# Late weights moved into the loop, row statistics in nine parts, and a selector built by additions

## The diff under test

It has four parts. The late weights (`woT`, `RWT`, `WVO`) are made behind the scores of steps 0 and 1, in bank 7, and the context of quad 1 is transposed behind the first scores of step 0. The statistics come in nine parts: batches 0 to 3 and 4 to 7 in the prologue with ScalarE's square roots, 8 to 23 in steps 0 to 2 (`EARLY`), and four batches in each of steps 3 to 12; their roots are now GpSimd's power -0.5 of 8 columns, seven times (`ROOTS`), and `scales` runs for 8, 16 and 32 columns in steps 4, 9 and 17. `pairsel` is made of two small selectors and one addition for each group, between the `expand_keys`; the owner marks and `build_lists` move behind the maxima of batch 0 and into iteration 4. The mask has a semaphore of its own, `QUANT` goes from 14 to 18, and SP's loads change order. Core of the diff:

```diff
-QUANT = 14
+QUANT = 18
+EARLY = (8, 13, 18, 24)
+ROOTS = {3: 8, 5: 16, 6: 24, 7: 32, 10: 40, 11: 48, 14: 56}
@@ SP
-            for c in range(3, XC):
-                load_x(c)
+            load_x(3)
+            load_x(4)
             load_ctxp(2)
             load_ctx(1, 1)
+            for c in range(5, XC):
+                load_x(c)
-                if q == 2:      # w1n;  w2n at q == 3
+                if q == 3:      # w1n;  w2n at q == 4
@@ GpSimd, prologue
-            for b in range(QB):
-                expand_keys(b)
-            step(nc.gpsimd.memset(pairsel[:], 0.0))
+            step(nc.gpsimd.memset(maskrow[:], 0.0))
+            step(nc.gpsimd.affine_select(out=maskrow[:], ...                  # [P, 77]
+            step(nc.gpsimd.memset(headpart[:], 0.0))
+            for part_ in range(PARTS):
+                step(nc.gpsimd.affine_select(out=headpart[:], ...             # [P, 16]
+            step(nc.gpsimd.memset(pairsel[:, :, 0:GH * SP]...[:, :, :, SK], 0.0))
+            step(nc.gpsimd.memset(pairsel[:, :, GH * SP:CC], 0.0))
+            expand_keys(0)
+            expand_keys(1)
             for g in range(G):
-                step(nc.gpsimd.affine_select(out=pairs, ...                   # once
-                for part_ in range(PARTS):
-                    step(nc.gpsimd.affine_select(out=pairs, ...
+                if g == 2:
+                    expand_keys(2)
+                step(nc.gpsimd.tensor_tensor(keys_of(pairsel[:, g]), maskrow[:]..., headpart[:, g * GH:(g + 1) * GH]..., ALU.add))
             pool.sem_inc(pairs_ready, 1)
-            for c in range(CH): ...  twelve tensor_copy of 117x4
+            expand_keys(3)
+            def mark_owners(): ...   six tensor_copy of 117x8
@@ GpSimd, loop
+            def inverse_roots(of, nth):
+                pool.wait_ge(var_ready, nth)
+                nc.gpsimd.tensor_tensor(rstd[:, of], ve[:, of], mhalf[:, 0:1].broadcast_to([P, of.stop - of.start]),
+                                        ALU.pow).then_inc(inv_ready, 1)
             for b in range(B + 1):
+                if b in ROOTS:
+                    inverse_roots(slice(ROOTS[b], ROOTS[b] + 8), 2 + ROOTS[b] // 8)
...
+                if 0 < b < B:
+                    add_bias(b)
                 if b < B:
-                    add_bias(b)
                     split_max(b)
                 if b == 0:
+                    add_bias(0)
+                    mark_owners()
+                if b == QB:
                     build_lists()
@@ VectorE, prologue
-            dve.wait_ge(qk_in, 16 * 3)
+            dve.wait_ge(qk_in, 16 * 2)
...
+            gather_stats(0, 4)
+            add_eps(slice(0, 4), 1)
+            dve.wait_ge(mask_in, 16)
...
-            gather_stats(0, FIRST)
-            add_eps(slice(0, FIRST), 1)
...
-            scales(slice(0, FIRST), 1)
+            scales(slice(0, 4), 1)
+            gather_stats(4, 8)
+            add_eps(slice(4, 8), 2)
...
+            scales(slice(4, 8), 2)
+            keep_late_weights(), keep_wvo(): the copies of bo, RWT, woT / WVO, now called in steps 0 / 1
@@ VectorE, loop, between take_max(t, 0) and take_max(t, 1)
-                if t < 4:
-                    gather_stats(FIRST * (2 * t + 1), min(FIRST * (2 * t + 3), B))
-                if t == 3:
-                    add_eps(slice(FIRST, B), 2)
+                if t < 3:
+                    gather_stats(EARLY[t], EARLY[t + 1])
+                if 3 <= t < 13:
+                    gather_stats(24 + 4 * (t - 3), 28 + 4 * (t - 3))
+                if t == 2:
+                    add_eps(slice(8, 16), 3)
+                    add_eps(slice(16, 24), 4)
+                if t in (4, 6, 8, 10, 12):
+                    add_eps(slice(16 + 4 * (t - 2), 24 + 4 * (t - 2)), 5 + (t - 4) // 2)
                 if t == 4:
-                    scales(slice(FIRST, B), 2)
+                    scales(slice(8, 16), 3)
+                if t == 9:
+                    scales(slice(16, 32), 4)
+                if t == 17:
+                    scales(slice(32, B), 5)
@@ ScalarE
-            roots_of(slice(0, FIRST), 1)
+            roots_of(slice(0, 4), 1)
...
+            roots_of(slice(4, 8), 2)                  # after make_xn(0, 1)
-                if t == 3:
-                    roots_of(slice(FIRST, B), 2)
@@ TensorE
-            keep_busy(4)
-            ... the late weights, transpose_ctx(1), keep_busy(2)
+            keep_busy(3)
+                if t == 0:
+                    transpose_ctx(1)                  # after scores(0, 0)
+                if t == 0:
+                    transpose_late_weights()          # after scores(0, 1)
+                if t == 1:
+                    multiply_late_weights()           # after scores(1, 1)
```

More of the change, by code:

```diff
@@ L91, in build @@
         pairsel = sb("pairsel", [P, G, CC], BF16)
+        maskrow = sb("maskrow", [P, SK], BF16)
+        headpart = sb("headpart", [P, H], BF16)
+        small_i = sb("small_i", [P, NE], I32)
         mask_i = sb("mask_i", [P, SK], I32)
@@ L381, in _ @@
-            pool.sem_inc(pairs_ready, 1)
-            for c in range(CH):
-                for i in (c, c + 1):
-                    for s in range(2):
-                        step(nc.gpsimd.tensor_copy(vm[:, s, c, :, SUM_AT[i]], own[:, c, i * HD:i * HD + 1].broadcast_to([CR, G])))
+            step(nc.gpsimd.memset(maskrow[:], 0.0))
+            step(nc.gpsimd.affine_select(out=maskrow[:], in_=maskrow[:], compare_op=ALU.not_equal, fill=1.0,
+                                         base=-MR, pattern=[[-1, SK]], channel_multiplier=1))
@@ new lines, in _ @@
+            step(nc.gpsimd.memset(headpart[:], 0.0))
+            for part_ in range(PARTS):
+                step(nc.gpsimd.affine_select(out=headpart[:], in_=headpart[:], compare_op=ALU.not_equal, fill=1.0,
+                                             base=-part_ * H, pattern=[[-1, H]], channel_multiplier=1))
+            step(nc.gpsimd.memset(pairsel[:, :, 0:GH * SP].rearrange("p g (i k) -> p g i k", k=SP)[:, :, :, SK], 0.0))
+            step(nc.gpsimd.memset(pairsel[:, :, GH * SP:CC], 0.0))
@@ new lines, in _, with mark_owners @@
+            expand_keys(0)
+            expand_keys(1)
+            for g in range(G):
+                if g == 2:
+                    expand_keys(2)
+                step(nc.gpsimd.tensor_tensor(keys_of(pairsel[:, g]), maskrow[:].unsqueeze(1).broadcast_to([P, GH, SK]),
+                                             headpart[:, g * GH:(g + 1) * GH].unsqueeze(2).broadcast_to([P, GH, SK]), ALU.add))
+            pool.sem_inc(pairs_ready, 1)
+            expand_keys(3)
+            def mark_owners():
+                for c in range(CH):
+                    for i in (c, c + 1):
+                        step(nc.gpsimd.tensor_copy(vm[:, :, c, :, SUM_AT[i]],
+                                                   own[:, c, i * HD:i * HD + 1].unsqueeze(2).broadcast_to([CR, 2, G])))
@@ L389, in build_lists @@
                                              pattern=[[1, P]], channel_multiplier=-1))
-                for i in range(E):
-                    step(nc.gpsimd.memset(rank[:, i:i + 1], float(E - i)))
-                for i in range(NE):
-                    step(nc.gpsimd.memset(region0[:, i:i + 1], float(i * REGION)))
+                step(nc.gpsimd.iota(small_i[:, 0:E], pattern=[[-1, E]], base=E, channel_multiplier=0))
+                step(nc.gpsimd.tensor_copy(rank[:], small_i[:, 0:E]))
+                step(nc.gpsimd.iota(small_i[:], pattern=[[REGION, NE]], base=0, channel_multiplier=0))
+                step(nc.gpsimd.tensor_copy(region0[:], small_i[:]))
                 step(nc.gpsimd.iota(num_i[:], pattern=[[1, NT]], base=0, channel_multiplier=0))
@@ L416, in add_bias @@
             def add_bias(b):
[L418 to L419 removed]
+                pool.wait_ge(bd_ready, 1)
                 pool.wait_ge(xn_ready, b // QB + 1)
@@ L529, in scales @@
             def scales(of, nth):
-                dve.wait_ge(sd_ready, nth)
-                step(nc.vector.reciprocal(rstd[:, of], sd[:, of]))
+                if nth <= 2:
+                    dve.wait_ge(sd_ready, nth)
+                    step(nc.vector.reciprocal(rstd[:, of], sd[:, of]))
+                else:
+                    dve.wait_ge(inv_ready, {3: 1, 4: 3, 5: 7}[nth])
                 step(nc.vector.tensor_tensor(sd[:, of], rstd[:, of], rstd[:, of], ALU.mult))
@@ L856, in _ @@
                 if name == "Wk":
-                    act.dma_start(mask_i[:], A["mask"][0, 0]).then_inc(qk_in, 16)
+                    act.dma_start(mask_i[:], A["mask"][0, 0]).then_inc(mask_in, 16)
             act.dma_start(wo_sb[:], A["Wo"][:, :]).then_inc(w_in, 16)
@@ L1189, in project @@
                 pe.wait_ge(oT_copied, b + 1)
+                if b == 0:
+                    pe.wait_ge(wvo_kept, 1)
                 if b < B - 1:
```

55 lines of the change are left out of this document (25 added, 30 removed).

## The computation

```python
n   = layernorm(x)                                   # statistics of every row of x
q   = heads(n) @ Wq.T;  k = heads(ctx) @ Wk.T;  v = heads(ctx) @ Wv.T
s   = softmax(where(mask == 0, -1e20, q @ k.T) / sqrt(8))
x   = x + tanh(g_xattn) * ((s @ v) @ Wo.T + bo)
h   = layernorm(layernorm(x)) * gamma + beta
p   = softmax(h @ router_w.T);  e = argmax(p)        # one of 8 experts
x   = x + tanh(g_ffn) * (shared(h) + max(p) * expert_e(h))   # two-layer, ternary weights
```

## Where the time went without the edit

| | us |
|---|---|
| median of 3 runs | 558.53 (557.37 to 559.1) |
| the profiled execution's own time | 557.49 |
| its span, first to last instruction | 555.7 |
| mean granted clock of TensorE | 0.945 of full |

### Profiler output for the unedited kernel

The page is one execution under the profiler, slowest core; times in us unless marked ns, Lnnn a source line. Parts: engine busy times, 40 slices in busy tenths (PEclk is TensorE's granted clock), DMA queues, the critical chain, the costliest instruction groups (busy, mean ns, idle before and its releaser), DMA issues.

```text
span 555.7 us, 19805 instructions
## 1 busy us (share of the span) xinstructions
PE 511.4 (92%) x6899; PEld 414.2 (75%) x6900; DVE 409.1 (74%) x1373; ACT 318.3 (57%) x750; POOL 377.6 (68%) x865
## 2 busy tenths in 40 slices
PE   3778999999999999999999999998898999999990
PEld 1346777877777777777777777776747999999990
DVE  3368666688898888887776766776667888888970
ACT  1415556666566657575666566455207777777760
POOL 8774365667878777778788787776621666665663
PEclk8757999999999999999999999999588999999996
DMA  6910423111111202201111112000122222222210
GB/s 168 245 30 13 134 61 96 51 51 40 56 47 52 63 23 74 58 29 56 49 54 59 38 47 68 13 17 26 41 78 55 79 75 75 73 77 77 74 50 10
DMA packets 53445, 34.49 MB, mean 62 GB/s; under 512 B 5906, under 2 KB 50782, under 8 KB 53360
## 3 DMA queue, kind: packets, MB, share of 16 engines
q1 hardware_dynamic: 46976, 24.38, 16.0%
q0 software_dynamic: 4352, 8.53, 4.6%
q10 hardware_dynamic: 2032, 0.46, 0.4%
HBM read 24.22 MB, written 9.65 MB: 61 GB/s over the span
## 4 chain that ended last, share of the span: by engine, by line
PE 48%; POOL 25%; issue 11%; DVE 10%; ACT 2%; DMA 1%; POOLq 1%; ACTq 0%; DVEq 0%
POOL rows L456 5%; PE PS L1107 5%; PE PS L1390 4%; POOL out L492 4%; PE PS L1124 4%; PE PS L1394 4%; PE PS L1152 3%; PE PS L1137 3%; PE PS L1371 3%; PE PS L1378 3%; PE PS L1064 3%; DVE nm L572 3%; PE PS L1094 3%; POOL vm L413 3%; PE PS L1161 2%
## 5 line engine op out<-in xcount | busy, mean ns | idle before, releaser
L572 DVE TENSOR_REDUCE nm<-PS 128x8 f32<-128x616 f32 x128 | 102.0, 797 | 52.3 <-PE PS L1107 48.9
L1124 PE MATMUL PS<-xT,kbd 32*117 32x128 f32 x1536 | 120.0, 288 | 0.0
L936 ACT ACTIVATE shared<-PS 117x768 f32<-117x768 f32 x128 | 104.1, 813 | 13.6 <-PE PS L1137 11.3
L1107 PE MATMUL PS<-kbd,xT 32*128 32x308 f32 x512 | 104.5, 485 | 0.0
L492 POOL DMA_INDIRECT out<-res,tok x72 | 70.9, 984 | 40.4 <-POOL tok L489 28.6
L1124 PEld LDWEIGHTS PS<-xT,kbd 32*117 32x117 f32 x1536 | 94.3, 179 | 0.1
L456 POOL DMA_INDIRECT rows<-X,pos_i x64 | 66.1, 1033 | 14.4 <-issue 9.5
L1137 PEld LDWEIGHTS PS<-moving,pairsel 128*117 128x117 bf16 x768 | 63.7, 140 | 3.7 <-issue 0.9
L1137 PE MATMUL PS<-moving,pairsel 128*117 128x128 bf16 x768 | 65.4, 222 | 0.1
L1107 PEld LDWEIGHTS PS<-kbd,xT 32*128 32x128 f32 x512 | 39.5, 188 | 33.8 <-issue 33.3
L1094 PE MATMUL PS<-maskneg,identb 128*128 128x308 bf16 x256 | 56.0, 301 | 5.2 <-DVE nm L572 5.1
(11 more groups left out here) (207 smaller groups left out, 1136.0 us busy)
## 6 DMA issues: line engine op xcount, KB each, us to landing
ctxq<-in_ctx SPq DMA_DIRECT2D x48, 154.0 KB
tin<-rows SPq DMA_DIRECT2D x72, 66.0 KB
X<-in_x SPq DMA_DIRECT2D x8, 512.0 KB, 6.8
ctxp<-in_ctx SPq DMA_DIRECT2D x16, 154.0 KB
ctxq<-in_ctx SPq DMA_DIRECT2D x16, 78.0 KB
ctxq<-in_ctx SPq DMA_DIRECT2D x16, 76.0 KB
out<-res,tok POOLq DMA_INDIRECT x72
w2n<-in_ew SPq DMA_DIRECT2D x1, 1024.0 KB, 6.2
```

Of the source, the lines that this page charges most:

```text
L572: nc.vector.tensor_reduce(nm[:, b % 2, 2 * u * GH:2 * (u + 1) * GH].rearrange("p (g i) -> p g i", g=2), PS[:, 0:2, 0:GK].rearrange("p g (i ...
L936: nc.scalar.activation(PT[:, b % 2, 2 * u:2 * u + 2, :], PS[0:CR, 2 + 2 * u:4 + 2 * u, 0:CH * P], ACT.Exp, scale=float(1.0 / np.sqrt(HD))) ...
L1107: ins = nc.tensor.matmul(PS[:, v, 0:GK].rearrange("p (i k) -> p i k", k=SK), xT[r, q % 2, j * P:(j + 1) * P], keys_of(kbd[r, q % 2, j]), s ...
L1124: nc.tensor.matmul(PS[0:CR, 2 + g, c * P:(c + 1) * P], kbd[r, q % 2, j, c * CR:(c + 1) * CR], xT[r, q % 2, j * P:(j + 1) * P], start=c == ...
```

## Expected

TensorE sets the loop from step 5, after a 25.5 us start and five slow steps. -7.2 - 8.4 - 0.9 + 2.0 + 2.9 + 1.0 = -10.6 from 557.49 gives 546.9, forecast 548.0 as median; range 545.0 to 556.0.

## Timing with the edit

Run time went down by 1.4%.

The changed kernel takes **550.38 us** (median of 4 runs, 547.72 to 551.29) against 557.95 for the kernel before beside it (4 runs, 556.08 to 559.1): a ratio of 0.9857, with a 95% interval of 0.9824 to 0.989. The profiled execution took 551.29, its span 549.5; before these were 557.49 and 555.7, so the profiled pair is 6.2 apart.

What follows compares the result with a forecast made beforehand.

Steps and rivals of the forecast that it cites:

- signs: Clock 1.00 to step 13, step 3 at about 33, steps 5 to 12 at 5.6; wrong: step 13 after 96.
- Start: Ahead of the loop: step 0 begins at 18.3 instead of 25.48, 7.2 us gained.
- The new late item named for step 1: In step 1, the second `copy_kp` waits for `expand_keys(3)`, behind the selectors, until 22.4; step 1 takes 5.1 us.
- Steps 0 to 2: First three loop steps, clock full from the first scores: 14.9 us against 23.31, 8.4 gained.
- clock at half: Clock stays at half or falls again in steps 0 to 2: gain only 3.2, time 555; chance 0.30.
- Steps 5 to 12: Loop with four statistics per step, VectorE sets 5.6 us: steps 5 to 8 lose 2.0, 9 to 12 lose 2.9.
- the cost of nothing for `build_lists`: Early steps: `build_lists` costs nothing since GpSimd idles over 4 us ahead of the splits; uncovered, 1.5 to 4 us once.
- powers bind GpSimd: Powers beyond 2.6 us each delay a split, seven times; gain gone at 4.1, 561 us at 4.6; chance 0.08.
- Steps 3 and 4: Loop steps 3 and 4 take 4.9 and 6.9 us, together 11.8 against 12.71: 0.9 gained.
- Step 17: Step with the scales of 32 columns: 1.4 us less 0.4 of cover, 1.0 lost.
- Statistics in full: No cover exists, so ten steps lose 1.27 us and not 0.5: gain 2.9, time 555.6; chance 0.08.

Runs made afterwards that it cites:

- filled kernel: The changed kernel with eight more filling matmuls (`keep_busy`) ahead of step 0 and in it, where TensorE waits; 548.98 us, ratio 0.9864.

## Looking back

### Why the prediction was right, and where its terms were off

The time was forecast at 548.0 us within 545.0 to 556.0 and came at 550.38, with every term of the sum in its direction. Not all of its signs came: the clock was not full to step 13, steps 5 to 12 took 6.3 us on average and not 5.6, and step 13 began at 96.10, just past the 96 named as a sign of being wrong. The start held; what was given back later was 9.7 us where the sum had 5.9.

**Start, -7.2 predicted, -6.8 measured.** Timeline of the changed kernel:

```profile
7.55 0.29 DVE L573 TENSOR_TENSOR wq_bd<-wq,headsel 128x128 f32<-128x128 f32 x1 [7.55 <-DMA wk<-in_Wk]
...
10.65 0.29 DVE L585 COPY MT<-PS 128x128 f32<-128x128 f32 x1
...
16.94 1.36 POOL L375 TENSOR_TENSOR kbd<-kp,rowsel 128x308 f32<-128x308 f32 x2
...
17.78 0.79 PE L1155 MATMUL PS<-kbd,xT 32*128 32x308 f32 x4 [1.12 <-POOL kbd L375]
...
22.09 0.82 DVE L595 TENSOR_SCALAR bo<-bo,tgx 128x128 f32<-128x128 f32 x1
22.12 0.71 POOL L375 TENSOR_TENSOR kbd<-kp,rowsel 128x308 f32<-128x308 f32 x1 [0.18 <-POOL pairsel L392]
...
22.92 0.41 ACT L968 COPY kp<-PS 128x308 f32<-128x308 f32 x1 [2.70 <-POOL kbd L375]
```

The weights came at 7.55 (7.0 taken), `MT` was in SBUF at 10.94 (10.5), and the first expansion began at 16.94 (16.4); the 0.4 at step 0 is this last half microsecond. It does not come from the weights: the keys lay in SBUF at 13.44, and TensorE had put its mask at 16.24 and then waited 1.12 us for the expansion. GpSimd was free at 14.5, and its eight new short passes took 2.4 us, not 1.9. So the selector's small parts, ahead of `expand_keys(0)`, are the last link of the new start. The new late item named for step 1 was there: the copy of the keys waits 2.70 us for the fourth expansion and starts at 22.92, 0.5 behind the 22.4 foretold. The selector's additions took 0.74 each (0.8).

**Steps 0 to 2, -8.4 predicted, -8.0 measured.** 15.29 us against 14.9, with the clock up. But this was one of two courses: the kernels with the moved statistics, the doubled powers and the earlier quantisation, whose engines run the same instructions up to step 3, had the half clock in a part of these steps in their profiled executions, and took 21.35, 17.27 and 20.81 us. The rival "clock at half" was thus no other mechanism but the other side of a draw, and 0.30 for it was no waste. Part of the hit is luck: the kernel that differs only in `QUANT` and its loads ran at 548.6 to 556.0 in eight of ten runs, and four runs of the changed kernel all came at 551.3 or less. The Trainium skill's "TensorE: Matmul & The Clock Gate", section "What's actually happening", says that the moment of the rise differs between runs; by that rule, the traces agree. And the nine parts won their 7.2 us here only because the clock was up as well.

**Steps 5 to 12, +4.9 predicted, +8.2 measured: the term that was too small.** The mechanism, VectorE sets the step, was right: steps 7 and 11, which have statistics and nothing else, take 5.56 us (5.6 predicted). The missing 3.3 us lie in four things. First, the clock, which the prediction had full to step 13: 1.4 (steps 9 and 10 of the filled kernel take 7.05 and 5.77, of the changed one 7.83 and 6.39), and 0.4 in step 5 (6.09 and 6.48). Second, each epsilon stands in the same place and costs its 0.2 us: steps 6, 8, 10 and 12; the prediction priced it in step 2 and left it out here. Third, step 12 has three operations of the ranks between its maxima as well; it takes 6.33, 0.6 more than step 8, which has the same statistics and epsilon. Fourth, GpSimd in steps 4 to 6. The timeline of GpSimd, and one row of TensorE, in the changed kernel:

```profile
45.57 0.29 POOL L404 TENSOR_SCALAR_AFFINE_SELECT trib<-onesb 128x128 bf16<-128x128 bf16 x1
...
48.59 1.66 POOL L476 TENSOR_TENSOR rstd<-ve,mhalf 128x8 f32<-128x8 f32 x1 [0.19 <-POOL padding L416]
50.20 0.61 POOL L429 TENSOR_TENSOR vm<-ctxq,own 117x192 f32<-117x192 f32 x1
...
52.66 0.22 POOL L448 TENSOR_TENSOR nm<-nm_rest,nm 128x16 bf16<-128x16 f32 x1
...
52.93 0.24 PE L1163 MATMUL PS<-identb,nm 128*48 128x128 bf16 x1 [0.31 <-POOL nm L448]
```

`build_lists` from 45.57 to 48.4 and the power behind it, 4.7 us in one block, leave the split of the maxima to end at 52.88, and TensorE waits 0.31 for it; in the filled kernel, which gets there without the slow step, it waits 0.98 and step 6 takes 6.81. In the changed kernel this costs 0.4 us (step 6 takes 6.14, step 8 5.76), in the filled one 1.05. The step that failed here is the cost of nothing for `build_lists`: it rested on idle time of GpSimd in the early steps, and a mean cycle of 5.0 us hid that two items stand next to each other. The 1.9 us for a power was high (1.65), so the cycle itself had room. The wait of 0.31 is also no longer than the longest of this kind in the same steps before (0.5), as foretold; the rival "powers bind GpSimd" came true only in the filled kernel, and only in this one place.

**Steps 3 and 4, -0.9 and -0.6.** Step 4 took 7.33 (6.9), 7.05 where the clock held.

**Step 17, +1.0 predicted, +1.5 measured.** Six operations of 128x32 were put at 1.4 us, and they took 2.4 with the gaps between them. Timeline of VectorE and GpSimd:

```profile
119.40 0.70 POOL L375 TENSOR_TENSOR kbd<-kp,rowsel 128x308 f32<-128x308 f32 x1
119.49 0.66 DVE L562 TENSOR_TENSOR sd<-rstd 128x32 f32<-128x32 f32 x1
120.18 0.19 DVE L563 TENSOR_TENSOR sd<-sd,ve 128x32 f32<-128x32 f32 x1
```

The first multiplication, 0.66 us, ends when GpSimd's expansion ends (120.10); the next of the same form takes 0.19. The Trainium skill's "SBUF — State Buffer", section "SBUF: two separate sides", says that a VectorE operation with two inputs in SBUF and a GpSimd operation that reads SBUF share ports under an exclusive lock that is held for the whole instruction; by that rule, the trace agrees. The sixth operation (0.45 at 121.41) runs beside GpSimd's bias addition in the same way; for the fourth (0.48 at 120.62), beside which GpSimd only issues an indirect transfer, the trace shows no such partner.

**Rivals and the sum.** "Statistics in full" had the right place and too high a price: step 7, which has nothing else of the change, went from 4.75 to 5.56 us, 0.81 of the 1.27, and step 11 from 5.38 to 5.56. Yet steps 5 to 12 lost 1.02 each on average, by what stands beside the statistics. On the footing of the profiled execution, 546.9 was foretold and 551.29 came: 3.3 of payback, 0.5 of step 17 and 1.1 of the first three terms too little, less the 0.4 of step 18. The median lies 0.9 below that execution where the forecast of 548.0 lay 1.1 above its own, so 2.4 remain.

**Open.** Why the clock falls behind a wait of 1.6 us in one execution and holds in another is not settled; nor is the effect of `QUANT` and of the load order on the whole time; nor why iterations 10 to 14 have room for a doubled power and iteration 3 has not; and the selector and the owner marks were not taken alone.

### What to carry to other kernels

Work is free only in the place where its engine waits: the same 1.27 us of statistics cost 0.2 to 0.8 us a step ahead of the maximum that TensorE waits for, and nothing behind the last thing that it waits for, as long as it fits into the wait that follows; with the scales beside it, it did not (steps 9 and 3 above). When two causes hold up the same stretch, test each with the other one gone, and price neighbours in a queue as a block, not by the engine's mean cycle. Read TensorE's clock by the duration of a matmul that recurs, and think of filling the pauses near a rise of the clock: with it the first three steps ran at the full clock in four profiled executions of four, and without any of it the half clock lasted to 29 us.
